# A table for the order of the first five convolution runs, with W2's forms and early c1 forms made on VectorE and a shorter elu

### What is the reference?

```python
# x: (4, 64, 64, 128) float32; layer 0
c1 = conv_same(elu(x), W1, b1)          # 3x3, 128 -> 128
c2 = conv_same(c1, W2, b2)              # 3x3, 128 -> 256
a, b = split(c2, 2, axis=-1)
c3 = a * sigmoid(b)
q, k, v = f @ Wq + bq, f @ Wk + bk, f @ Wv + bv     # f = c3 as 4096 tokens; 4, 4 and 16 wide
x = x + c3 + (softmax(strictly causal q k^T / 4) v, tiled 8 times) @ W3 + b3
# layer 1
t = layernorm(x); x = x + (t t^T) t
# then 64 experts, each on the top 8 tokens of a softmax over tokens, added back
```

### What was edited?

The first five runs get their steps from a written table (HEAD); before, all steps were placed by distances behind the runs. VectorE makes the sums of W2's columns, in two halves (the c2b half first), where GpSimd made them whole; ScalarE's high parts and VectorE's low parts of W2 come in the same halves. VectorE also makes the forms of c1 for groups 0 and 1. The negative part of x goes through Relu and Exp on ScalarE, so that VectorE's elu is one operation. The reduction of W3, the masks and the scaling of wq become steps of their own, and the load of the masks and small weights is issued after that of group 2. Not shown: the VectorE and ScalarE functions of the low and high parts, cut in halves in the same way, and the waits on W3.

```diff
--- before.py
+++ after.py
-C_BY_DVE = (2,)
+C_BY_DVE = (0, 1, 2)
...
-    out += [("foldq", 0)]
+    out += [("foldq", 0), ("w3",)]
...
+HEAD_RUNS = 5
+HEAD = [
+    ("load", 0), ("load", 1), ("small_in",), ("load", 2), ("rest_in",), ("load", 3), ("load", 4),
+    ("exp_x", 0), ("w1_own",), ("elu", 0), ("w1_sums",), ("forms_x", 0), ("exp_x", 1), ("w1_low",),
+    ("high_x", 0), ("low_x", 0), ("elu", 1), ("w2_own", 1), ("forms_x", 1),
+    ("high_x", 1), ("w2_own_low", 1), ("low_x", 1), ("small",),
+    ("copy_m", "c1", 0), ("add_m", "c1", 0), ("exp_x", 2), ("elu", 2), ("forms_x", 2), ("high_x", 2), ("pixels", "c1", 0),
+    ("low_x", 2), ("copy_m", "c1", 1), ("add_m", "c1", 1), ("forms_c", 0), ("high_c", 0), ("w2_forms", 1), ("low_c", 0),
+    ("w2_sums", 1), ("pixels", "c1", 1), ("forms_c", 1), ("copy_m", "c1", 2), ("add_m", "c1", 2), ("w2_own", 0),
+    ("w2_sum_low", 1), ("high_c", 1), ("low_c", 1),
+    ("w2_forms", 0), ("exp_x", 3), ("w2_sums", 0), ("pixels", "c1", 2), ("w2_own_low", 0), ("w2_sum_low", 0),
+    ("elu", 3), ("forms_x", 3), ("copy_m", "c2b", 0), ("add_m", "c2b", 0), ("high_x", 3), ("pixels", "c2b", 0),
+    ("low_x", 3), ("forms_c", 2), ("tanh", 0), ("high_c", 2), ("scales",), ("low_c", 2), ("masks",),
+    ("copy_m", "c2a", 0), ("add_m", "c2a", 0),
+]
...
-    out = [[("load", 0), ("load", 1), ("small_in",), ("exp_x", 0), ("exp_x", 1), ("w1_sums",), ("elu", 0),
-            ("forms_x", 0), ("w1_own",), ("w1_low",), ("high_x", 0), ("low_x", 0), ("load", 2), ("exp_x", 2),
-            ("w2",), ("elu", 1), ("forms_x", 1)]]
+    out = [HEAD]
     out += [[r] for r in runs]
     for n, (k, g, part) in enumerate(runs):
         def later(d, *steps):
-            out[min(n + 1 + d, len(runs))] += steps
+            if n + d >= HEAD_RUNS * CHUNKS:
+                out[min(n + 1 + d, len(runs))] += steps
...
+        if (k, g, part) == ("c1", 3, 1):
+            later(0, ("exp_x", 4), ("elu", 4), ("forms_x", 4))
...
+                if n == g == half == 0:
+                    pe.wait_ge(s_lo, 6)
...
+            def w2_own(half):
+                cut = slice(C * half, C * half + C)
+                act.wait_ge(s_w2, 16)
+                act.activation(w2s[:, 0, :, 0, cut], w2r[:, :, 0, cut], ACT.Copy)
+                act.activation(w2s[:, 0, :, 3, cut], w2r[:, :, 2, cut], ACT.Copy, scale=-1.0).then_inc(s_w2h, 1)
...
-                act.activation(elu_rows(g)[:, rows, 1:1 + IW], xi[:, g % 2, rows, :], ACT.Exp).then_inc(elu_exp.sem, 1)
+                e = elu_rows(g)[:, rows, 1:1 + IW]
+                act.activation(e, xi[:, g % 2, rows, :], ACT.Relu, scale=-1.0).then_inc(elu_neg.sem, 1)
+                act.wait_ge(elu_neg.sem, elu_neg.at(g))
+                act.activation(e, e, ACT.Exp, scale=-1.0).then_inc(elu_exp.sem, 1)
...
+            def w2_forms(half):
+                cut = slice(C * half, C * half + C)
+                raw = w2r[:, :, :, cut]
+                dve.wait_ge(s_w2, 16)
+                make_weights(dve, raw, w2f[:, :, :, cut], s_w2f, 3 * W2_ORDER[half])
...
+            def w3_sum():
+                dve.tensor_copy(w3s[:, C:C + 1], con[:, K_DEN:K_DEN + 1])
+                dve.tensor_reduce(w3s[:, 0:C], zt[:, 0:HEADS * C].rearrange("p (h c) -> p c h", h=HEADS), AX.X,
+                                  ALU.add).then_inc(s_w3, 1)
...
-                dve.tensor_scalar(e, e, 1.0, -1.0, ALU.min, ALU.add).then_inc(elu_min.sem, 1)
-                dve.wait_ge(elu_min.sem, elu_min.at(g))
-                dve.scalar_tensor_tensor(out=e, in0=xi[:, g % 2, rows, :], scalar=0.0, in1=e, op0=ALU.max,
-                                         op1=ALU.add).then_inc(elu_out.sem, 1)
+                dve.scalar_tensor_tensor(out=e, in0=e, scalar=-1.0, in1=xi[:, g % 2, rows, :], op0=ALU.add,
+                                         op1=ALU.max).then_inc(elu_out.sem, 1)
...
-            def w2_forms():
-                pool_e.wait_ge(s_w2, 32)
-                make_weights(pool_e, w2r, w2f, s_w2f)
```

More of the change, by code:

```diff
@@ L212, in conv_steps @@
         if part == CHUNKS - 1:
-            later(PIX_LATER, *([("small",)] if (k, g) == ("c1", 0) else []), ("pixels", k, g))
+            later(PIX_LATER, ("pixels", k, g))
             if k == "c1":
@@ L423, in make_forms, with make_weights @@
             return eng.tensor_tensor(dst[:, :, 2, :], d2, d1, ALU.subtract)
-        def make_weights(eng, raw, dst, done):
+        W2_ORDER = {1: 0, 0: 1}
+        def make_weights(eng, raw, dst, done, first=0):
             eng.tensor_tensor(dst[:, :, 0, :], raw[:, :, 0, :], raw[:, :, 2, :], ALU.add).then_inc(done, 1)
-            eng.wait_ge(done, 1)
+            eng.wait_ge(done, first + 1)
             eng.tensor_tensor(dst[:, :, 1, :], dst[:, :, 0, :], raw[:, :, 1, :], ALU.subtract).then_inc(done, 1)
-            eng.wait_ge(done, 2)
+            eng.wait_ge(done, first + 2)
             eng.tensor_tensor(dst[:, :, 0, :], dst[:, :, 0, :], raw[:, :, 1, :], ALU.add).then_inc(done, 1)
@@ L450, in program @@
         s_rows = semaphore("rows_zeroed")
+        s_masks = semaphore("masks_in")
+        s_w3 = semaphore("w3_summed")
         s_held = semaphore("held")
@@ L455, in program @@
         elu_exp = signal("elu_exp")
-        elu_min = signal("elu_min")
+        elu_neg = signal("elu_negative_part")
         elu_out = signal("elu_out")
@@ L599, in load_small, with load_rest @@
                 sp.dma_start(con[:, :], consts).then_inc(s_con, 16)
+                sp.dma_start(cols[:, :], columns).then_inc(s_cb, 16)
                 sp.dma_start(T[:, :, :].rearrange("p t c -> p (t c)")[:, 0:18 * C],
                              w2.rearrange("p t c -> p (t c)")).then_inc(s_w2, 16)
-                sp.dma_start(zr[:, 0:2, :], masks).then_inc(s_w2, 16)
-                sp.dma_start(cols[:, :], columns).then_inc(s_cb, 16)
+            def load_rest():
+                sp.dma_start(zr[:, 0:2, :], masks).then_inc(s_masks, 16)
                 sp.dma_start(wqs[:, :], wqkv).then_inc(s_b, 16)
@@ L642, in _ @@
                     load_small()
+                if st[0] == "rest_in":
+                    load_rest()
                 if st[0] == "foldq":
@@ L849, in mix @@
             def mix(g):
+                pe.wait_ge(s_w3, 1)
                 pe.wait_ge(a_out.sem, a_out.at(g))
@@ L1063, in w1_sums, with w2_sums, masks_high @@
                 act.activation(w1s[:, 0, :, 1:3, :], w1f, ACT.Copy, scale=0.5).then_inc(s_w1h, 1)
-            def w2_own():
-                act.wait_ge(s_w2, 32)
+            def w2_own(half):
[3 more added lines that the diff above has]
+                act.activation(w2s[:, 0, :, 3, cut], w2r[:, :, 2, cut], ACT.Copy, scale=-1.0).then_inc(s_w2h, 1)
+            def w2_sums(half):
+                cut = slice(C * half, C * half + C)
+                act.wait_ge(s_w2f, 3 * W2_ORDER[half] + 3)
+                act.activation(w2s[:, 0, :, 1:3, cut], w2f[:, :, :, cut], ACT.Copy, scale=0.5).then_inc(s_w2h, 1)
+            def masks_high():
                 act.wait_ge(s_con, 16)
-                act.activation(w2s[:, 0, :, 0, :], w2r[:, :, 0, :], ACT.Copy)
-                act.activation(w2s[:, 0, :, 3, :], w2r[:, :, 2, :], ACT.Copy, scale=-1.0).then_inc(s_w2h, 1)
+                act.wait_ge(s_masks, 16)
                 act.activation(identr[:, :], ident, ACT.Copy)
@@ L1074, in w2_own @@
                                ACT.Copy).then_inc(s_seta, 1)
-            def w2_sums():
-                act.wait_ge(s_w2f, 3)
-                act.activation(w2s[:, 0, :, 1:3, :], w2f, ACT.Copy, scale=0.5).then_inc(s_w2h, 1)
             def small():
@@ L1160, in turned @@
             def turned(g):
+                act.wait_ge(s_w3, 1)
                 act.wait_ge(mmm.sem, mmm.at(midx[("zt", g)]))
                 act.activation(zt[:, GT * g:GT * g + GT], ring(("zt", g)), ACT.Copy).then_inc(zt_out.sem, 1)
-            stages = {"w1_sums": w1_sums, "w2": w2_own, "w2_sums": w2_sums, "small": small, "ready": ready,
+            stages = {"w1_sums": w1_sums, "w2_own": w2_own, "w2_sums": w2_sums, "masks": masks_high, "small": small, "ready": ready,
                       "exp_x": exp_x, "high_x": high_x, "copy_m": copy_m, "high_c": high_c, "tanh": tanh, "qkv": qkv,
@@ L1267, in w1_low, with w2_own_low, w2_sum_low, scales @@
                 low_sum(w1f, w1s)
[L1269 to L1274, removed]
+            def w2_forms(half):
+                cut = slice(C * half, C * half + C)
+                raw = w2r[:, :, :, cut]
+                dve.wait_ge(s_w2, 16)
+                make_weights(dve, raw, w2f[:, :, :, cut], s_w2f, 3 * W2_ORDER[half])
+            def w2_own_low(half):
+                cut = slice(C * half, C * half + C)
+                dve.wait_ge(s_w2h, 2 * W2_ORDER[half] + 1)
+                low_own(w2r[:, :, :, cut], w2s[:, :, :, :, cut])
+            def w2_sum_low(half):
+                cut = slice(C * half, C * half + C)
+                dve.wait_ge(s_w2h, 2 * W2_ORDER[half] + 2)
```

(17 more changed lines are left out.)

### What does the profiler show before the change?

The page is one execution under the profiler, slowest core; times in us unless marked ns, Lnnn a source line. Parts: engine busy times, 40 slices in busy tenths (PEclk is TensorE's granted clock), DMA queues, the critical chain, the costliest instruction groups (busy, mean ns, idle before and its releaser), DMA issues. The chain is left out here.

```text
span 398.4 us, 6378 instructions; the slowest of 8 cores (393.0 to 398.4 us)
## 1 busy us (share of the span) xinstructions
PE 344.1 (86%) x2364; PEld 254.1 (64%) x2364; DVE 270.5 (68%) x624; ACT 161.2 (40%) x273; POOL 131.1 (33%) x149
## 2 busy tenths in 40 slices
PE   4656798797899999997998998999988886698995
PEld 1556798797797887785876664655533685376322
DVE  4999956694776977756867968989831348673023
ACT  2443424241414433433434544556577327722001
POOL 5464476876673353330230121110210027400000
PEclk9668699998989999998999999999999999889998
DMA  7610100300000000000000006917900079619902
GB/s 181 181 41 2 34 33 2 86 0 0 2 2 0 29 0 28 0 2 27 2 1 28 0 2 174 317 63 221 331 3 2 3 213 321 239 52 322 338 30 107
DMA packets 8031, 34.03 MB, mean 85 GB/s; under 512 B 1344, under 2 KB 1984, under 8 KB 4800
## 3 DMA queue, kind: packets, MB, share of 16 engines
q1 hardware_dynamic: 8000, 33.62, 26.6%
HBM read 32.57 MB, written 1.05 MB: 84 GB/s over the span
## 5 line engine op out<-in xcount | busy, mean ns | idle before, releaser
L1381 DVE TENSOR_REDUCE mpart<-ps 128x1 f32<-128x512 f32 (+2 forms) x144 | 86.2, 637 | 24.8 <-PE ps L791 23.8
L1148 ACT ACTIVATE ex<-ps 128x512 f32<-128x512 f32 (+1 forms) x136 | 75.0, 586 | 69.2 <-PE ps L813 52.3
L718 PE MATMUL ps<-cp,w2s 128*128 128x256 f32 (+1 forms) x576 | 93.7, 301 | 3.8 <-issue 2.5
L718 PEld LDWEIGHTS ps<-cp,w2s 128*128 128x128 f32 x576 | 83.9, 202 | 11.0 <-issue 6.3
L813 PE MATMUL ps<-qm,kst 128*128 128x512 f32 (+2 forms) x144 | 52.9, 400 | 4.8 <-DVE kst L1362 2.6
L791 PE MATMUL ps<-kst,qst 128*128 128x512 f32 (+2 forms) x144 | 56.0, 408 | 0.7 <-DVE kst L1362 0.6
L718 PE MATMUL ps<-xp,w1s 128*128 128x256 f32 (+1 forms) x252 | 40.9, 315 | 7.7 <-DVE xp L1314 7.0
L718 PEld LDWEIGHTS ps<-xp,w1s 128*128 128x128 f32 x252 | 37.0, 213 | 12.7 <-issue 7.6
L843 PE MATMUL ps<-ex,vs 128*17 128x512 f32 (+2 forms) x288 | 38.4, 562 | 2.9 <-ACT ex L1148 2.9
L813 PEld LDWEIGHTS ps<-qm,kst 128*128 128x128 f32 x144 | 26.2, 190 | 19.3 <-ACT ex L1148 8.5
L791 PEld LDWEIGHTS ps<-kst,qst 128*128 128x128 f32 x144 | 27.1, 193 | 15.1 <-ACT ex L1148 7.7
(11 more groups left out here) (203 smaller groups left out, 564.7 us busy)
## 6 DMA issues: line engine op xcount, KB each, us to landing
wa<-in_f SPq DMA_DIRECT2D x11, 1024.0 KB, 13.7
late<-in_f SPq DMA_DIRECT2D x6, 1024.0 KB, 15.1
xn<-in_x_nat SPq DMA_DIRECT2D x8, 256.0 KB, 3.9
zt<-in_f SPq DMA_DIRECT2D x2, 1024.0 KB, 8.1
T<-in_f SPq DMA_DIRECT2D x2, 1024.0 KB, 7.6
z<-in_f SPq DMA_DIRECT2D x2, 1024.0 KB, 10.8
xi<-in_x_cm SPq DMA_DIRECT2D x6, 320.0 KB, 3.0
T<-in_w SPq DMA_DIRECT2D x1, 1152.0 KB, 10.5
```

What stands on the lines that cost most here:

```text
L718: mm = pe.matmul(acc[:, a, dst, :], w[:, wi, dy, form, lo:lo + C], x[:, xi_, src, form, :], start=(m == wi == xi_ == 0), stop=(m >= HALF - ...
L1148: act.activation(ex[:, n % ESL, 0:w], ring(("exp", g, u))[:, 0:w], ACT.Exp).then_inc(e_out.sem, 1)
L1381: dve.tensor_reduce(mpart[:, g % 2, r, c:c + 1], ring(st)[:, 0:w], AX.X, ALU.max).then_inc(smax.sem, 1)
```

### How long did it take before?

| what | value |
| --- | --- |
| time, median of 3 runs (lowest to highest) | 400.93 us (399.23 to 400.96) |
| the profiled execution's own time | 400.35 us |
| its span on the slowest core, core 7 (all cores 393.0 to 398.4) | 398.4 us |
| TensorE matmul busy (PE) | 344.1 us, 86% |
| VectorE busy (DVE) | 270.5 us, 68% |
| ScalarE busy (ACT) | 161.2 us, 40% |
| GpSimd busy (POOL) | 131.1 us, 33% |
| 10 to 50 us: PE, DVE busy | 26.1, 39.4 us |
| 64 to 130 us: PE, DVE busy | 59.4, 46.6 us |

### Faster or slower?

Change in run time: -0.61%.

The kernel became a little faster: 398.46 us, median of 19 runs, beside 400.28 us of the kernel before, also 19 runs. The ratio is 0.9939 with a 95% interval from 0.9915 to 0.9963, so the change is worth about 2.4 us (the medians alone differ by 1.8), where 9 had been forecast. In some of these runs, and in most runs of the experiments, some cores were granted clearly less of TensorE's clock than the others (down to 0.82) and took longer, so this ratio leaves such runs out, and of the experiments the text compares only the positions of steps in the head (the part up to the first q and k) and the spans of cores whose clock was at least 0.965.

The account below looks back on a forecast made before the run. VectorE, not TensorE, was taken to bound the kernel until the fifth convolution run ends; the terms summed to 8 to 10 us off the head, 9 taken and carried whole to the end: 392 us, range 386.5 to 397.

Parts of the forecast that it names:

- VectorE bounds the head: Until the fifth convolution run ends, VectorE is the bound, busy 39.4 of 40 us between 10 and 50 us.
- GpSimd's work on W2's forms slowed VectorE: VectorE's stretched operations between 15 and 45 us lose an estimated 10 to 11 us beside GpSimd; most should come back.
- VectorE sheds 6 to 7 us: Net VectorE work saved, after adding about 3.5 us of W2 forms and twice 1.5 us of c1 forms.
- c2b 0 starts 8 to 10 us earlier, at 35 to 37 us: c2b needs only one half of W2, so its start moves from 45.11 us to about 35 to 37 us.
- the third convolution run (c1 2) hardly waits: In the head, TensorE's third run then hardly waits; before, waits ahead of runs were 4.36, 3.47 and 2.48 us.
- the longer elu on ScalarE hides ahead of the first run: ScalarE's longer elu, two operations of 0.7 us, is hidden ahead of TensorE's first convolution run.
- the reduction of W3 leaves the way to q and k: The 2.1 us reduction of W3 no longer stands ahead of the first q and k.
- 8 to 10 us come off the head and are carried whole to the end: The head's summed gain is 8 to 10 us, taken as 9, all of it reaching the kernel's end.
- The way to lose that was named: Fixed table makes VectorE wait in order, W2's c2a half late, c1 forms stretched: 403 us; slower had chance 0.04.

### Why was the prediction wrong?

The forecast was 392 us and 8 to 10 us gained in the first part of the kernel (the head, up to the first q and k), carried whole to the end; the kernel took 398.46 us, a gain of 2.4 us by the ratio of comparable runs.

**The main cause: the head's early gain ends at GpSimd's gate of group 0, which finishes at the same time as before.** Counted from the first convolution matmul, the first convolution with W2 (c2b 0) starts 7.6 us earlier, at 22.40 us instead of 29.97. The gate, whose product q and k are made of, ends at 43.36 us instead of 43.39. Two things took the gain. First, VectorE's last step ahead of the gate, the pixels of c2a 0, came only 3.3 us earlier, because much of what VectorE had done ahead of c2b 0 now stands behind its start (the low parts of W2's c2a half and the elu and forms of x 3, 5.4 us on the slowest core). Second, these 3.3 us were lost on GpSimd, which waits for the elu of the next group of x (x 4) and makes its forms (2.65 us) ahead of the gate. Runs with another order show both. With the forms of x 4 moved behind the gate, and nothing else, q and k came 2.3 us earlier than in the changed kernel and the first maxima of the softmax 2.0 us earlier. With, beside that, VectorE's pixels of c2a 0 and elu of x 4 put ahead of its forms of c1 2 and ScalarE's copy of c2a 0's sums earlier, these pixels ended 6.9 us earlier than before the change and the gate 6.4 us, at 36.98 us.

- *That VectorE bounds the head*: right, and it is still the busy engine there; on the slowest core of the changed kernel it is busy 9.65 of the 10 us from 30 to 40 and 9.22 of the next 10.
- *That GpSimd's work on W2's forms slowed VectorE*: right. With W2's forms put back on GpSimd, VectorE's short operations beside them took 1.30 us instead of 0.49, and c2b 0 started 3.3 us later, though VectorE had less to do. The Trainium skill, page "SBUF — State Buffer", section "SBUF: two separate sides", says that a VectorE operation with two SBUF inputs and a GpSimd operation that reads SBUF lock each other out for a whole instruction. The trace agrees: the stretched ones are such operations, and both engines started one each in 1.2 to 1.9 us.
- *That VectorE sheds 6 to 7 us*: the step was mis-sized. From the first convolution matmul until VectorE had done both the pixels of c2a 0 and the elu it had done by then before, its busy time fell from 38.5 to 34.4 us on the mean, 4.1 us. The forms of c1 were put at 1.5 us each; they took 2.6 each, beside GpSimd's sums. The contention did not go, part of it moved to the operations that the change brought.
- *That c2b 0 starts 8 to 10 us earlier, at 35 to 37 us*: nearly right, 7.6 us earlier, and at 39.0 us on the slowest core, whose first matmul started 1.1 us later than that of the slowest core before.
- *That the third convolution run (c1 2) hardly waits*: wrong; it stands 3.36 us between its halves, until VectorE has made the pixels of c1 1 behind W2's forms and other work.
- *That the longer elu on ScalarE hides ahead of the first run*: right; from ScalarE's start on x 0 to the first matmul it takes 6.53 us, before 6.92. What VectorE's shorter elu brings by itself no run shows.
- *That the reduction of W3 leaves the way to q and k*: right by the trace, which no run isolated. Before, q and k started 1.6 us behind the gate, when VectorE had done this reduction (2.10 us) and, behind it, the scaling of wq and its bias; now both are out of the way and q and k start 0.15 us behind the gate. That is the 1.5 us gained at q and k: by the trace, the part of the gain that lasted came from this step, to which the sum gave no size of its own, and not from the early start of c2b 0.
- *That 8 to 10 us come off the head and are carried whole to the end*: this is the step that failed. The gain was rated at the start of c2b 0, and the sum has no term for what VectorE and GpSimd still had to do between there and the gate: 7.6 us earlier at the start of c2b 0 became 0.0 us at the gate. What reaches q and k does reach the end, as far as the means show: 1.5 us there, 1.8 at the first maxima and 2.5 at the end of the spans, the last a rough figure, as single cores lie between 379.3 and 383.3 us before and between 375.6 and 381.5 us after.
- *The way to lose that was named*, a table that makes VectorE wait in order and eats the gain, with the forms of c1 stretched: most of what happened, though not to the end; the kernel became 2.4 us faster, not slower.

What stays open is how much of the early gain another order could keep. With the gate ahead of the forms of x 4, three further changes of the order brought q and k to 40.5 to 41.6 us, at best 0.75 us ahead of the gate's move alone, and none brought the first maxima forward by more than 0.05 us. In the two with the early pixels the gate was done at about 37 us, and q and k waited for small setup steps that the order had left late: first 5.1 us for ScalarE's masks and then, with these earlier, 4.2 us for VectorE's scaling of wq and its bias. No run put both early, and none reduced VectorE's work by itself, so these runs do not tell whether the order or VectorE's remaining work is the bound. The low part of c1 2, which the next W2 run (c2b 1) reads, ended at 42.2 to 42.3 us in these two orders; with the gate's move alone c2b 1 started at 43.21, so such an order could bring c2b 1 forward by an estimated 1 us at most (from these two numbers). Nor does the time of all 8 cores show that moving the gate pays.

### What carries over to other kernels?

Rate a gain at the last step that its successors wait for, here the gate, and not where an engine first becomes free: work that is moved behind a point is not removed. Before moving a step, read on each engine's timeline what stands ahead of the step that releases the next stage; here 2.65 us of work for later stood ahead of 1.26 us that q and k waited for. And the longest wait of a stretch need not be on the path: taking away one of 3.3 us by an earlier copy moved q and k by 0.1 us, while reordering for one of 2.05 us moved them by 2.3.

### What was not expected of the hardware?

Waits of TensorE cost more than themselves. In the run with only ScalarE's copy of c2a 0's sums moved, TensorE waited 2.94 us for the pixels and 2.74 us for the gate on core 4; from 56.85 to 60.60 us its granted clock was 0.50, which is the level of 1.2 GHz, and the nine matmuls behind q and k took 2.91 us, there and on the other seven cores. With the gate moved ahead of the forms of x 4, and so no wait ahead of q and k, the clock was 1.00 and the same nine took 1.64 to 1.65 us on all 8 cores. The changed kernel lies between: with the gate waited for, they took 1.64 to 1.65 us on three cores and 2.11 to 2.69 on five, and the length of that one wait does not decide it (2.19 us left the clock at 1.00 on core 0, 2.05 us went with 0.50 on core 3). So with the copy moved the first maxima came 1.2 us later although q and k came no later.

VectorE's forms of c1 2 took 1.53 us beside an idle GpSimd, and 4.2 us beside its forms of x 4 (1.79, 1.50 and 0.94 us for the three operations), in the order with the pixels of c2a 0 and the masks early.
